# The order in which a graph-layer kernel's buffers are allocated in SBUF

## The edit

No instruction, shape or wait is altered. Tiles of a multiple of 2,048 bytes per partition (`h`, its parts, the residual, `merged_sb`, `y`, `normed`, `zeros`) now follow the weights directly, then the two identity matrices of 512 bytes each, and the small tiles come last. What stands ahead of the diff is a multiple of 2,048 bytes long in all.

```diff
         w_in = sb("w_in", [P, NW, D])
         w_hi = sb("w_hi", [P, NW, D], F32R)
         w_lo = sb("w_lo", [P, NW, D], F32R)
-        params_sb = sb("params_sb", [P, NPAR])
+        h = sb("h", [P, 2, COLS])
+        h_hi = sb("h_hi", [P, 2, COLS], F32R)
+        h_lo = sb("h_lo", [P, 2, COLS], F32R)
         resid = sb("resid", [P, COLS])
         resid_hi = sb("resid_hi", [P, COLS], F32R)
         resid_lo = sb("resid_lo", [P, COLS], F32R)
-        gain = sb("gain", [P, 2])
+        merged_sb = sb("merged_sb", [P, COLS])
+        y = sb("y", [P, COLS])
+        normed = sb("normed", [P, COLS])
+        zeros = sb("zeros", [P, COLS], F32R)
         ident = sb("ident", [P, P])
         ident_r = sb("ident_r", [P, P], F32R)
-        ln_eps = sb("ln_eps", [P, 1])
-        zeros = sb("zeros", [P, COLS], F32R)
-        h = sb("h", [P, 2, COLS])
-        h_hi = sb("h_hi", [P, 2, COLS], F32R)
-        h_lo = sb("h_lo", [P, 2, COLS], F32R)
-        merged_sb = sb("merged_sb", [P, COLS])
-        y = sb("y", [P, COLS])
+        params_sb = sb("params_sb", [P, NPAR])
         stats = sb("stats", [P, TILES, 6])
...
         scale = sb("scale", [P, TILES])
-        normed = sb("normed", [P, COLS])
         neg_mean = sb("neg_mean", [P, TILES // 2])
+        gain = sb("gain", [P, 2])
+        ln_eps = sb("ln_eps", [P, 1])
```

## The computation

```python
def _cxin_conv(x, a, eps, W, b):
    ax = a @ x
    h = ax + (1.0 + eps[0]) * ax
    for i in range(L):                    # L = 3
        h = jax.nn.relu(h @ W[i].T + b[i])
    return h
out1 = _cxin_conv(x1, adj, eps1, W1, b1)
out2 = _cxin_conv(x2, adj, eps2, W2, b2)
merged = jnp.concatenate((out1, out2), axis=1)
y = merged @ Wm.T + bm
result = _layernorm(x1 + y)
```

## The kernel as it stood

| what | value |
|---|---|
| median of three runs | 413.14 us |
| profiled execution's own time, its span | 413.34 us, 411.6 us |
| granted clock | 0.998 |
| PE busy, share of the span | 404.7 us, 98% |
| DVE busy | 257.3 us, 62% |
| ACT busy | 201.9 us, 49% |
| share of PE in the chain that ended last | 98% |
| mean DMA rate | 180 GB/s |

### Its profile

One profiled execution on the slowest core, in us unless ns is written; L12 is line 12 of the kernel. 1 busy time (PEld: TensorE's weight loads), 2 busy tenths in 40 slices (PEclk: granted clock), 3 DMA queues, 4 the chain that ended last, 5 costly groups with the idle time before them and its releaser, 6 DMA issues.

```text
span 411.6 us, 5182 instructions
## 1 busy us (share of the span) xinstructions
PE 404.7 (98%) x1781; PEld 332.0 (81%) x1781; DVE 257.3 (62%) x410; ACT 201.9 (49%) x247; POOL 15.0 (4%) x24
## 2 busy tenths in 40 slices
PE   8999999999999999999999999999999999999994
PEld 5888888888888888888888888888888888888883
DVE  4988786367662876618666396644866368663364
ACT  5875654455444544445543464435744355344122
POOL 1005300000000000000000000000000000000000
PEclk9999999999999999999999999999999999999999
DMA  7998785348543485435844267441964428641000
GB/s 275 401 402 306 213 285 169 103 135 290 172 150 107 168 295 161 153 102 178 283 138 154 88 231 253 153 153 51 295 199 152 144 93 288 207 153 51 2 26 25
DMA packets 23033, 74.12 MB, mean 180 GB/s; under 512 B 2608, under 2 KB 4016, under 8 KB 23024
## 3 DMA queue, kind: packets, MB, share of 16 engines
q1 hardware_dynamic: 21744, 71.51, 51.5%
q0 software_dynamic: 560, 1.84, 1.3%
q10 hardware_dynamic: 720, 0.66, 0.5%
HBM read 71.90 MB, written 2.10 MB: 180 GB/s over the span
## 4 chain that ended last, share of the span: by engine, by line
PE 98%; DVE 1%; POOL 0%; issue 0%; DVEq 0%; ACT 0%; POOLq 0%
PE acc L313 27%; PE acc L314 27%; PE acc L315 27%; PE mlp L341 3%; PE mlp L339 3%; PE mlp L340 2%; PE acc L326 1%; PE acc L329 1%; PE spare L421 1%; PE acc L333 1%; PE merged L341 1%; PE merged L339 1%; PE merged L340 1%; PE turned L354 1%; PE spare L368 0%; PE merged L379 0%
## 5 line engine op out<-in xcount | busy, mean ns | idle before, releaser
L313 PE MATMUL acc<-a_hi,x_hi 128*128 128x512 f32 x496 | 194.1, 391 | 0.0
L314 PE MATMUL acc<-a_hi,x_lo 128*128 128x512 f32 x496 | 193.6, 390 | 0.0
L315 PE MATMUL acc<-a_lo,x_hi 128*128 128x512 f32 x496 | 193.1, 389 | 0.0
L600 DVE TENSOR_TENSOR a_lo<-a_in,a_hi 128x1024 fp32r<-128x1024 f32 x124 | 151.7, 1236 | 58.2 <-ACT a_hi L461 57.0
L461 ACT CAST a_hi<-a_in 128x1024 fp32r<-128x1024 f32 x124 | 127.7, 1047 | 32.1 <-DMA a_in<-adj_t 30.8
L315 PEld LDWEIGHTS acc<-a_lo,x_hi 128*128 128x128 f32 x496 | 93.1, 188 | 19.9
L314 PEld LDWEIGHTS acc<-a_hi,x_lo 128*128 128x128 f32 x496 | 93.1, 188 | 19.8
L313 PEld LDWEIGHTS acc<-a_hi,x_hi 128*128 128x128 f32 x496 | 93.1, 188 | 19.8
L481 ACT ACTIVATE h<-mlp,params_sb 128x512 f32<-128x512 f32 x44 | 30.4, 692 | 88.6 <-PE mlp L341 88.6
L605 DVE CAST h_hi<-h 128x512 fp32r<-128x512 f32 x59 | 25.1, 426 | 60.9 <-ACT h L481 53.9
L609 DVE TENSOR_TENSOR h_lo<-h,h_hi 128x512 fp32r<-128x512 f32 x59 | 40.9, 693 | 2.0
(11 more groups left out here) (78 smaller groups left out, 170.2 us busy)
## 6 DMA issues: line engine op xcount, KB each, us to landing
a_in<-adj_t SPq DMA_DIRECT2D x124, 512.0 KB, 4.0
a_in<-adj_t SPq DMA_DIRECT2D x8, 256.0 KB, 5.8
out<-normed POOLq DMA_DIRECT2D x7, 256.0 KB, 4.5
x_sb<-x SPq DMA_DIRECT2D x6, 256.0 KB, 6.2
x_in<-x SPq DMA_DIRECT2D x6, 256.0 KB, 5.8
w_in<-wts SPq DMA_DIRECT2D x1, 512.0 KB, 7.1
x_sb<-x ACTq DMA_DIRECT2D x2, 128.0 KB, 4.7
x_in<-x ACTq DMA_DIRECT2D x2, 128.0 KB, 5.2
```

What stands on the lines that cost most here:

```text
L313: nc.tensor.matmul(acc[b][:, :], xh, ah, start=(t == 0), stop=False)
L314: nc.tensor.matmul(acc[b][:, :], xl, ah, start=False, stop=False)
L315: last = nc.tensor.matmul(acc[b][:, :], xh, al, start=False, stop=(t == T - 1))
L600: nc.vector.tensor_tensor(a_lo[:, s, :], a_in[:, g % LOADS, :], a_hi[:, s, :].bitcast(F32), ALU.subtract).then_inc(a_lo_ready, 1)
```

## On the chip

The kernel needs nearly the same time, 0.49% less.

The changed kernel takes 411.25 us (median of six runs, 410.94 to 411.56) against 413.24 us before on the same chip: a ratio of 0.9951, 95% interval 0.994 to 0.9961. Its profiled span is 409.9 us, where that of before is 411.6 us. The number and order of the instructions on every engine are the same.

What follows compares the result with a forecast made beforehand. The prediction took TensorE to bound the kernel. 45 layers and 7 merges at 0.04 us each save 2.1 us, with little expected from the transposes, giving 411.0 us, 8 times in 10 between 409.9 and 413.4.

Steps and rivals of the forecast that it cites:

- What bounds the kernel: Whole kernel: the chain of waits is 98% PE, so only a changed spacing of matmuls changes the time.
- The sum: At h's matmuls in 45 layers and 7 merges: 0.04 us saved each, 2.1 us in all, on the chain.
- The transposes: End of each chunk: 0.14 us lost behind them, at most 1.0 us over 7 chunks; little gain expected from moving the identity.
- The reason: Layers' matmuls on h: small tiles push h's parts off the adjacency's remainder, costing 0.04 us per layer; sharing it ends this.
- The rival that the loss came from changing weights or bank: At the layers' matmuls: changing weights or bank causes the loss, so nothing moves; a time within 0.2% was given 0.26.
- 1,584 bytes of small tiles: Ahead of h's parts: sizes in the code, 548 + 8 + 512 + 512 + 4, taken as their offset from the adjacency's remainder.

## Afterwards

### Why the prediction was right, and where its reason was not

**The cause.** The kernel became 2.0 us faster (413.24 to 411.25 us) because `h_hi` and `h_lo`, the moving operands of the layers' matmuls (those of 512 columns), now lie a multiple of 512 bytes from the stationary operands (those of 128x128, each loaded ahead of its matmul, in 188 ns in the mean), where before they lay 128 bytes past one. With these two buffers alone moved, the kernel before took 411.04 us; with these two alone put back, the changed kernel took 413.08 us. Nothing else of the change moves the time measurably.

**What bounds the kernel: right.** The prediction took TensorE for the limit, so that only the spacing of its matmuls counts. TensorE is busy for 98% of the span. Its busy time fell from 404.7 to 402.0 us while VectorE's and ScalarE's stayed within 0.2 us.

**The sum: right in size.** The prediction read 0.04 us lost at each of 45 layers and 7 merges, 2.1 us, from five steps from one layer to the next, of 15 matmuls each, that took 17.20 us in place of 17.00. After the change five steps take 17.00 us, and the stretch of the trace from the first chunk's steady matmuls to the last layer on h's parts is 2.18 us shorter. A merge, with six matmuls on h's parts in a row, lost slightly more than a layer: from its first start to the fifteenth behind it, 3.45 us passed before (226.94 to 230.39) and 3.40 after (226.19 to 229.59); 45 times 0.04 and 7 times 0.05 make 2.15 us. The forecast was 411.0 us. In the profiled execution 0.41 us went back to the start, where a transfer of x landed later (the cast behind it started at 8.76 us in place of 8.34); whether the other runs share that is not shown.

**The transposes: right.** The prediction expected little from the new address of the identity matrix that the four transposes at the end of each chunk use. From one chunk's transposes to the next one's the time fell from 49.74 to 49.44 us, and 0.12 us of loss per chunk is still there after the transposes.

**The reason: only half right.** The prediction said that h's parts lose time because they don't share the adjacency's remainder of 2,048 bytes. Two runs refute that. With h's parts 1,024 bytes off that remainder the kernel took 410.75 us, with no loss. With the adjacency's and h's parts moved together by 1,664 bytes, so that they shared one, it took 421.51 us, and each matmul started 233.3 ns after the last in place of 226.7. When the stationary operands were moved by the same 1,664 bytes, it took 410.93 us at 226.7 ns. So the partner is the stationary operand, x's parts or the weights; in this kernel these happened to have the adjacency's remainder, and that the wrong partner gave the right forecast was luck. (That last move also took along x's own buffers and the one in which the adjacency arrives, which TensorE doesn't read; no run moves the stationary operands alone.) And 128 bytes of distance cost as much as 1,664 (413.23 us), so it is the remainder of 512 bytes, or of 256, that counts. The even stretch on the adjacency agrees: its distances from x's tiles go through all multiples of 512 bytes, at 226.7 ns throughout. The rival that the loss came from changing weights or bank falls too, as moving h's parts alone took it away.

**Two smaller misses.** The prediction added up 1,584 bytes of small tiles from the code; in the program `params_sb` takes 576 bytes in place of 548, and `gain` and `ln_eps` take 32 each in place of 8 and 4, so the distance was 1,664. The remainder of 512 happens to differ (48 or 128), though both are off zero. And before the adjacency's and h's parts were moved together, 431 us was expected, with the 0.04 us taken as 13 ns for each of three matmuls; the kernel took 421.51 us. The trace of the kernel before shows where the rest of the 0.04 us goes:

```profile
203.58 0.40 PE L339 MATMUL mlp<-h_hi,w_hi 128*128 128x512 f32 x1
...
204.28 0.39 PE L313 MATMUL acc<-a_hi,x_hi 128*128 128x512 f32 x1
...
205.66 0.39 PE L313 MATMUL acc<-a_hi,x_hi 128*128 128x512 f32 x1
```

The three starts on h took 0.70 us in place of 0.68, and the six that follow on the adjacency 1.38 us in place of 1.36: half of the loss is the 6.7 ns of each misplaced matmul, and half is paid on the way back to the even spacing.

**What stays open.** Why a distance costs is not shown. In the slow stream of 233.3 ns the weight loads last 188 ns as in the fast one, while a matmul is recorded for 395 ns in place of 389. All stationary operands of these matmuls share one remainder of 512 bytes, so it isn't shown either whether a matmul's own weights count or those that are loaded for the next one. The moving operand's place alone does not set the pace: with the moving operands at the slow remainder, moving the stationary ones, and with them buffers that TensorE doesn't read, brought 233.3 ns back to 226.7.

### What to carry to other kernels

Where a profile shows TensorE at 98% and some matmuls of one shape spaced wider than others, compare the addresses of the moving and the stationary operands: here fp32r moving operands 1,664 bytes off their stationary operands' remainder cost 6.7 ns of 226.7 per matmul (2.9%) in a steady stream, and 0.04 us for each short detour of three, as did 128 bytes. Where the operands are multiples of 512 bytes long, as here, allocating them first and small tiles last keeps them in step at no cost (411.25 us, against 411.04 with h's parts alone moved). Read the addresses from the program rather than add up sizes, and measure the pace from distances of many starts, since durations of overlapping matmuls (389 against 395, 387 and 398 ns) show that something changed but not what it costs.

### What was unexpected of the hardware

- The start of an operand relative to its partner set TensorE's pace: with moving and stationary operands both at a remainder of 1,792 of 2,048 bytes, or at 1,792 and 128, the same instructions ran at 226.7 or 233.3 ns, at a granted clock of 0.996 to 0.998, and the kernel took 410.93 or 421.51 us.
- A detour to misplaced operands costs about 20 ns on its own three matmuls (0.70 us in place of 0.68) and another 20 ns on the next six (1.38 us in place of 1.36), which are not misplaced.
